# A mixture's dispatch multiply, from fp32 operands to fp32r operands with the tokens in two halves

### What does this kernel compute?

```python
dispatched = jnp.einsum('tec,td->ecd', sec, x_flat)     # sec: 0/1, token x expert x place
h = jax.nn.gelu(jnp.einsum('ecd,edh->ech', dispatched, c_fc), approximate=False)
out = jnp.einsum('ech,ehd->ecd', h, c_proj_e)
return jnp.einsum('tec,ecd->td', cb, out)               # cb: sec times the token's gate
```

### What was edited?

`disp` is now written as fp32r into the idle `w1_hi`. ScalarE rounds the tokens to fp32r (`xn_hi`) and GpSimd subtracts that from the tokens (`xn_lo`), both into the idle `w1_lo`. TensorE multiplies each half with the matrix, so there are eight matmuls instead of four, all with fp32r operands. On VectorE the addition of `tln` to `x` stands behind the two copies that follow the dispatch, not ahead of them.

```diff
-        disp = probs[:, 0].rearrange("p h t k -> p h (t k)")
+        disp_r = w1_hi[:, :, 0:E * CAP]
+        disp = disp_r.bitcast(F32)
+        xn_hi, xn_lo = (w1_lo[:, half, 0:TT * C].rearrange("p (t c) -> p t c", t=TT) for half in range(KC))
...
                     if n == 2:
+                        pool.wait_ge(xn_hi_ready, 1)
+                        pool.tensor_tensor(xn_lo[:, :, :], xn[:, :, 0:C], xn_hi[:, :, :].bitcast(F32), ALU.subtract).then_inc(xn_lo_ready, 1)
                         pool.wait_ge(gates_ready, n + 1)
...
                 if cfg["cap"]:
+                    act.wait_ge(xT_psum, TT * (k + 1))
+                    act.activation(xn_hi[:, :, :], xn[:, :, 0:C], ACT.Copy).then_inc(xn_hi_ready, 1)
                     logit_exps()
                     return places()
...
+                pe.wait_ge(xn_hi_ready, 1)
                 for t in range(TT):
                     pe.wait_ge(disp_ready, t + 1)
                     for c in range(KC):
-                        ins = pe.matmul(bank[B_XD[c]][0:CH, :], xn[:, t, c * CH:(c + 1) * CH], disp[:, t],
-                                        start=(t == 0), stop=(t == TT - 1))
+                        for q, part in enumerate((xn_hi, xn_lo)):
+                            if t == 0 and c == 0 and q == 1:
+                                pe.wait_ge(xn_lo_ready, 1)
+                            ins = pe.matmul(bank[B_XD[c]][0:CH, :], part[:, t, c * CH:(c + 1) * CH], disp_r[:, t],
+                                            start=(t == 0 and q == 0), stop=(t == TT - 1 and q == 1))
                 ins.then_inc(xd_psum, 1)
...
                     for t in range(TT):
-                        dve.tensor_tensor(disp[:, t].rearrange("p (e c) -> p e c", e=E),
+                        dve.tensor_tensor(disp_r[:, t].rearrange("p (e c) -> p e c", e=E),
...
                     gate()
 
-                    then(dve.tensor_tensor(x[:, :, :], x[:, :, :], tln[:, :, :], ALU.add))
                     dve.wait_ge(xd_psum, 1)
                     dve.tensor_scalar(xdT[:, 1], bank[B_XD[1]][0:CH, :], lnw[:, 1, 1:2], None, ALU.mult).then_inc(xd_dve, 1)
                     dve.wait_ge(combT_psum, 1)
                     dve.tensor_copy(combT[:, 0:2, :].rearrange("p a t -> p (a t)"), bank[B_HT[0]][:, :]).then_inc(combT_dve, 1)
+                    then(dve.tensor_tensor(x[:, :, :], x[:, :, :], tln[:, :, :], ALU.add))
```

More of the change, by code:

```diff
@@ L225, in metaformer_kernel @@
         disp_ready, comb_ready = sem("dispatch_ready"), sem("combine_ready")
+        xn_hi_ready, xn_lo_ready = sem("xn_high_ready"), sem("xn_low_ready")
         xd_psum, xd_act, xd_dve = sem("dispatched_psum"), sem("dispatched_act"), sem("dispatched_dve")
```

### What did one profiled run look like?

How to read it: one execution, slowest core, us unless ns; L and a number is a source line. 1 busy time by engine, 2 the same in 40 slices (tenths; PEclk the granted TensorE clock), 3 DMA queues, 4 the chain that set the end, 5 groups by cost and what they waited for, 6 DMA issues and landing times.

```text
span 476.8 us, 9352 instructions
## 1 busy us (share of the span) xinstructions
PE 447.4 (94%) x3260; PEld 385.6 (81%) x3260; DVE 337.3 (71%) x764; ACT 232.0 (49%) x591; POOL 138.4 (29%) x175
## 2 busy tenths in 40 slices
PE   8998999999999899999999897999899999989997
PEld 6776899997676889998677575746699999979997
DVE  3676989995475989996475377421498999887674
ACT  1485455641285665641195058132266565455452
POOL 6011466561011465561001101020055656300000
PEclk9999999999999999999999799999999999999999
DMA  5760155610670155720599403306026566325550
GB/s 156 263 131 2 67 202 154 218 57 1 227 211 1 68 174 174 210 72 0 162 239 246 114 1 92 109 1 231 1 74 211 163 198 197 126 91 182 185 200 20
DMA packets 19364, 62.38 MB, mean 131 GB/s; under 512 B 4041, under 2 KB 6914, under 8 KB 19330
## 3 DMA queue, kind: packets, MB, share of 16 engines
q1 hardware_dynamic: 19330, 61.93, 42.0%
HBM read 59.82 MB, written 2.10 MB: 130 GB/s over the span
## 4 chain that ended last, share of the span: by engine, by line
PE 60%; issue 16%; DVE 7%; ACT 6%; DMA 5%; POOL 3%; SPq 1%; POOLq 0%; DVEq 0%
PE bank L997 23%; PE bank L1005 10%; PE bank L1017 7%; ACT probs L546 5%; PE bank L1019 3%; PE bank L799 2%; PE bank L824 2%; DMA rel<-rel_scratch 2%; PE bank L731 2%; POOL rstd L407 2%; DMA w<-in_M_w_dram 2%; PE bank L692 1%; PE bank L780 1%; PE bank L838 1%; PE bank L974 1%
## 5 line engine op out<-in xcount | busy, mean ns | idle before, releaser
L997 PE MATMUL bank<-xT_hi,w_hi 128*128 128x256 f32 x408 | 109.2, 289 | 1.6 <-issue 1.6
L1282 DVE TENSOR_TENSOR w_lo<-w,w_hi 128x512 fp32r<-128x512 f32 x102 | 96.9, 988 | 2.1
L631 ACT ACTIVATE hid<-bank,b 128x256 f32<-128x256 f32 x150 | 62.8, 471 | 68.7 <-PE bank L997 68.5
L997 PE MATMUL bank<-xT_hi,w_lo 128*128 128x256 f32 x408 | 82.0, 282 | 0.0
L997 PEld LDWEIGHTS bank<-xT_hi,w_hi 128*128 128x128 f32 x408 | 77.9, 191 | 3.9 <-issue 3.8
L460 POOL TENSOR_TENSOR w_hl<-w,consts 128x384 fp32r<-128x384 f32 x50 | 52.5, 1050 | 73.6 <-PE bank L1019 69.9
L997 PEld LDWEIGHTS bank<-xT_hi,w_lo 128*128 128x128 f32 x408 | 63.4, 191 | 0.0
L462 POOL TENSOR_TENSOR w_hl<-w,w_hl 128x384 fp32r<-128x384 f32 x50 | 59.0, 1179 | 3.9
L1005 PE MATMUL bank<-w,hid 128*128 128x192 f32 x308 | 56.4, 327 | 2.5 <-issue 2.5
L583 ACT ACTIVATE w_hi<-w 128x512 fp32r<-128x512 f32 x102 | 58.3, 627 | 0.0
L997 PE MATMUL bank<-xT_lo,w_hi 128*128 128x256 f32 x204 | 57.7, 283 | 0.0
(11 more groups left out here) (169 smaller groups left out, 661.3 us busy)
## 6 DMA issues: line engine op xcount, KB each, us to landing
w<-in_M_w_dram SPq DMA_DIRECT2D x34, 768.0 KB, 5.6
w<-in_M_w_dram SPq DMA_DIRECT2D x33, 576.0 KB, 4.0
w<-in_M_w_dram SPq DMA_DIRECT2D x9, 288.0 KB, 2.9
wqkv<-in_A_wqkv_dram SPq DMA_DIRECT2D x4, 432.0 KB, 7.1
rel_scratch<-relall SPq DMA_DIRECT2D x4, 372.0 KB, 2.3
wproj<-in_A_wproj_dram SPq DMA_DIRECT2D x4, 288.0 KB, 8.3
wqkv<-in_M_w_dram SPq DMA_DIRECT2D x2, 576.0 KB, 23.6
rel<-rel_scratch SPq DMA_DIRECT2D x10, 96.0 KB
```

Source lines behind the costliest of these rows:

```text
L631: ins = act.activation(hid[:, 2 * b + c, :], bank[B_H[b]][:, c * T:(c + 1) * T], FUNC[cfg["act"]], bias=b1[:, kb, bass.ds(at, 1)])
L997: ins = pe.matmul(bank[B_H[b]][:, c2 * T:(c2 + 1) * T], w, xs, start=(q == 0), stop=(q == 4))
L1282: dve.tensor_tensor(w1_cols(w1_lo, b), w1_cols(w1[s], b), w1_cols(w1_hi, b).bitcast(F32), ALU.subtract)\
```

### How long did it take before?

| | |
|---|---|
| time, median of 3 | 475.11 us |
| time of the profiled execution | 478.6 us |
| its span | 476.8 us |
| mean granted TensorE clock | 0.992 of full |
| PE busy | 447.4 us (94%) |
| DVE (VectorE) busy | 337.3 us (71%) |
| ACT (ScalarE) busy | 232.0 us (49%) |
| POOL (GpSimd) busy | 138.4 us (29%) |
| dispatch multiplies (L890) | from 309.99 us, 3.67 us |

### What did the forecast say?

One chain bounds the kernel here: dispatch matrix, dispatch multiplies, eviction, up-projection. Dispatch shorter by 1.7 us, less 0.1 us for losses: 475.1 - 1.6 = 473.5 us, range 472.7 to 474.9.

### What happened to the run time?

The kernel needs nearly the same time, 0.37% less.

The kernel takes 473.2 us (median of 20 runs, 472.49 to 477.06) against 475.15 us before (median of 20 runs, 474.32 to 478.14). The ratio is 0.9963, with a 95% interval from 0.9945 to 0.9982: faster, by 0.2% to 0.55%.

What follows compares the result with a forecast made beforehand.

Steps and rivals of the forecast that it cites:

- the dispatch's length is paid in full: Chain from dispatch matrix to first up-projection: eviction starts 0.03 us after the 3.67 us dispatch, up-projection 0.10 us after eviction.
- The size of the gain: Dispatch multiply on TensorE: eviction moves from 313.70 to about 311.95, 1.7 us gained, 1.6 us after losses.
- The prediction's pass: One fp32r dispatch matmul of 512 columns: about 0.22 us, estimated as twice the 0.12 us for 256 columns.
- The losses: Eviction beside GpSimd's products, and low half perhaps brushing the routing's first VectorE steps: 0.1 us taken off together.
- The side work: Halves made beside the path: high on ScalarE by about 305.2, low on GpSimd by 306.5, 3.5 us early.
- The moved add: Add of x on VectorE, moved behind the copies: leaves VectorE free for the earlier eviction; no size given.
- The rival: Dispatch fp32r passes need 0.43 us each, nothing gained, GpSimd contention costs VectorE some tenths: 475.7 us or more; slower 0.04.

### Why was the prediction right, and where its terms were off?

**The main cause.** The kernel is faster because the dispatch's multiply is shorter and the evictions, and behind them the up-projection, waited for nothing else as long: eight fp32r matmuls of 512 columns took 2.06 us where four fp32 ones took 3.67 us. With the multiply alone put back in fp32, and all the rest of the change kept, the kernel took 474.54 us, 0.9992 of the kernel before (0.9975 to 1.0009, so no change from it shows). The stretch from the start of the dispatch matrix to the first up-projection, 5.31 us before the change and 3.89 us after it, went back to 5.47 us. With the low half's four matmuls left out of the changed kernel, it shrank from 3.89 to 3.12 us. The Trainium skill, FP8 and Floating Point Precision, section "TensorE Precision Notes", says that true fp32 takes four passes through the array; the traces agree roughly, with 0.87 us for one fp32 matmul and 0.23 us for one fp32r matmul of the same shape, a factor of 3.7.

**That the dispatch's length is paid in full.** The prediction read from the trace before that every microsecond of the dispatch reaches the up-projection. This held, but for the 0.19 us below. VectorE's and ScalarE's evictions waited for the last matmul before the change and after it, and the up-projection for the evictions. Of 1.61 us gained on TensorE, 1.42 us reached the up-projection. From there the distance between the two traces stays the same, to 0.2 us, through the two remaining mixtures.

**The size of the gain.** The prediction took 1.7 us from the dispatch and gave 0.1 us back: 1.6 us, 473.5 us. The traces show 1.42 us in the stretch; the medians differ by 1.95 us (475.15 to 473.2 us), and the ratio's interval holds 0.9 to 2.6 us. The interval is too wide to tell 1.4 from 1.6. Among the runs with a mean clock of 0.999 or above the changed kernel has a median of 472.98 us, the one with the fp32 multiply put back 474.42 us and the kernel before 474.59 us (both in another series): 1.44 and 1.61 us. What the medians show beyond 1.42 us isn't assigned to anything, so it is in part luck that 473.5 us came within 0.3 us of 473.2. The prediction's pass, one fp32r matmul of 512 columns, was sized at 0.22 us and measured 0.23 us, the first of them 0.28 us; that is 0.1 us of the shortfall.

**The losses.** The prediction took off 0.1 us for them and 0.19 us were lost, at other places than it named. Contention was expected at VectorE's eviction beside GpSimd's products: that eviction took 0.75 us, as before. Making the low half was expected to slow the routing a little: from the copy of the logits to the dispatch matrix VectorE took 3.17 us before and after (306.07 to 309.24, 302.00 to 305.17). What was lost instead is 0.09 us between the matrix and the first matmul and 0.10 us at the start of VectorE's eviction. The second comes with the moved add: with the add moved and nothing else changed, the eviction was 0.10 us behind ScalarE's, and with the add ahead of it again, and GpSimd kept out of the way, it was not. The first is in every run with the new operands, even with the fp32 multiply back (0.84 us instead of 0.75). At both places the trace after has a separate wait instruction just ahead, of 0.05 us, one on TensorE's queue and one on VectorE's:

```profile
L896 PEldq EVENT_SEMAPHORE  x1: 51/51/51, 305.9 to 305.9; - x1
L1409 DVEq EVENT_SEMAPHORE  x1: 50/50/50, 308.1 to 308.1; - x1
```

The trace before has neither. On TensorE the late start and the separate wait go together in all seven profiled kernels, and on VectorE in the five whose eviction waited for the dispatch (three late with the wait, two without both). That points to the waits and not to the new place of the matrix; no run changed a wait alone.

**The side work.** Making the two halves on ScalarE and GpSimd was said to end 3.5 us ahead of the dispatch. The high half took 0.51 us and the low half 0.99 us, done at 302.06, 3.95 us ahead of the first matmul.

**The moved add.** The change also moves the addition of `tln` to `x` behind VectorE's copies. The prediction gave that one clause, that it leaves VectorE free for the earlier eviction, and no price. It is worth 0.59 us of the 1.42: with the add alone put back ahead of the eviction the stretch was 4.48 us. The add then started 0.03 us behind GpSimd's first product (0/1 matrix times gates) and took 1.43 us. Before the change the order was the other way round:

```profile
311.53 0.56 DVE L1398 TENSOR_TENSOR x<-x,tln 128x384 f32<-128x384 f32 x1
311.56 2.43 POOL L491 TENSOR_TENSOR probs<-probs,gates 128x512 f32<-128x512 f32 x2 [8.53 <-DVE gates L1339]
```

The add took 0.56 us and the first of the two products 1.43 instead of 1.04 us, and neither mattered, because the dispatch ran until 313.66. In the changed kernel, with the add put back early and the products held until the dispatch was through, the add took 0.56 us again and the stretch was 3.81 us. The Trainium skill, SBUF — State Buffer, section "Who interferes with whom", says that a VectorE instruction with two SBUF inputs and a GpSimd instruction that reads SBUF contend for a shared read path, and that issue order decides which of them blocks. These traces agree in both orders. So the shorter dispatch took away the slack that had hidden this, and without the move 0.59 of the 1.42 us would have gone.

**The rival.** The strongest way to slower was that the fp32r matmuls would start 0.43 us apart, like the records of the fp32 ones. They started 0.23 us apart.

### What carries over to other kernels?

A 0/1 matrix loses nothing by rounding, so only the other operand has to be split: two fp32r matmuls replace one of fp32 at 0.47 us against 0.87 us per 512 columns, if the splitting finds idle engines and time. Here it took ScalarE and GpSimd 1.65 us one behind the other (300.41 to 302.06), and they had 5.6 us. When a step on the critical path gets shorter, look again at everything that had been hidden under it. Here a 0.56 us add, harmless before, would have become 1.43 us beside a GpSimd product and taken back 0.6 us. The next such limit is already in sight: with four of the eight matmuls left out, VectorE's eviction waited for VectorE itself, which made the gates until 0.13 us after the dispatch's end.

### What did the runs show of the hardware that was not expected?

- A VectorE add with both inputs in SBUF (128x384) and a GpSimd product (128x512) hold each other up, and 0.03 us decide which one: started 0.03 us ahead, the add took 0.56 us and the product 1.43 us; started 0.03 us behind, the add took 1.43 us and the product 1.04 us. GpSimd started 0.13 to 0.14 us after the gates were done in the two kernels whose GpSimd had no low half to make, and 0.07 to 0.08 us after it in the four where it had made one and waited for the gates alone. VectorE's add, where it came next, started 0.10 us after them with and without the low half, so the shift of 0.06 us reverses the order of the two. In the first two the wait for the gates is a separate instruction ahead of the product (before: `L490 POOLq EVENT_SEMAPHORE`, ending at 311.46), in the four it is not; whether that is the reason wasn't tried.
- VectorE's eviction starts 0.10 us later when the add no longer stands ahead of it. The waits for VectorE's own earlier results then fall on the eviction together with that for the dispatch. In the three profiled kernels where that is so and the eviction waited for the dispatch, the trace has a separate wait instruction of 0.05 us ahead of it, and the eviction starts 0.10 us behind ScalarE's; in the three with the add ahead of it there is none. It fits that the separate wait costs the 0.10 us, but no run changed it alone.
- TensorE's granted clock stood at half, 1.2 GHz, for some microseconds in some executions. In the kernel before it was 0.50 of full from 269 to 274 us (the third number from the end):

```profile
269.00:274.00 5.00, 5.00 (x10) 2.79 (x9) 0.55 (x2) 0.00 (x0) 0.00 (x0) 0.50 0.01 5
```

  That left it 3.35 us further behind. The three profiled executions with such a dip ahead of the dispatch (the kernel before, the one with only the add moved, the one with the products held back) all had it between 264 and 276 us, with a mean there of 0.72, 0.86 and 0.72. In the kernel before, TensorE had been idle for 1.77 us ahead of its transposes at 266.82 and for 0.35 us ahead of 268.31; in the changed kernel it had idled for 1.77 and 0.36 us at the same places, and the clock stayed full. Of the runs in the timed series that have a clock on record, 11 of 59 with the fp32 multiply had a mean of 0.996 or below, and 19 of 42 with fp32r. Whether the change has a part in that, and what the runs with a dip have in common, stays open.
